# Counting tokens one job earlier, and another order of work at the end of the last two batches, with POOL taking half of one quantising

## What was changed

It moves the counting products ahead of the first product of keys (`COUNT_AFTER` 3 to 2). Between batches the two transposes of the next context go ahead of the last key sum. In the last batch's end the products out, the spreads of the reciprocals and the normalisings are interleaved in another order, the first maxima stand between normalisings, and the first addition stands ahead of the token scales. In the tail all eight wide products stand ahead of the two products down; ScalarE copies the spread scales from PSUM to SBUF (into `recip_b`, free by then); VectorE quantises tiles 0 to 3 of the last batch but one and POOL tiles 4 to 7, after VectorE's; the additions of the products down move behind the taps.

```diff
--- before.py
+++ after.py
@@ -782,7 +782,7 @@
 
         wkv, kT, v, rows, rowsT, ln_col = T["wkv"], T["kT"], T["v"], T["rows"], T["rowsT"], T["ln_col"]
         KV_JOBS = [("ctx", 0), ("ctx", 1)] + [("k", f) for f in range(PAIRS)] + [("v", f) for f in range(8)]
-        COUNT_AFTER, ROOT_AFTER, N_BEFORE_ROOT = 3, 5, 10
+        COUNT_AFTER, ROOT_AFTER, N_BEFORE_ROOT = 2, 5, 10
 
         names = ("w_in b1_in b1_turned b1_ready all_w2_in ctx_in ln_in wkv_in rows_ready kv_mm kv_copied stats_ready std_ready xn_ready turned xnT_ready "
                  "logit_mm shifted exp_done onehot_ready masks_ready count_mm slot_ready owner_ready scattered "
@@ -1237,7 +1237,7 @@
         names = ("wq_in w_in bo_in stats_ready std_ready ones_ready ctx_in lat_ready ctx_ready bo_added "
                  "pro_mm pro_act pro_dve scores exp clipped summed values evicted sums recip_ready recip_out recip_in normed wo_mm wo_added dve_own pool_own "
                  "ffn_in taps_in w_summed rows_ready tern_ready bank_written bank_read "
-                 "d_stats_ready d_std_ready xq_ready undo_spread wide_scaled centre silu top_done up_spread hq_ready tail_written tail_read pick_ready recip_spread").split()
+                 "d_stats_ready d_std_ready xq_ready undo_spread wide_scaled centre silu top_done up_spread hq_ready tail_written tail_read pick_ready recip_spread up_copied pool_scaled").split()
         S = {n: sem(n) for n in names}
 
         gathered = [sem(f"gathered{g}") for g in range(BATCH)]
@@ -1272,6 +1272,9 @@
 
             return score_ps[:, n % 4, :]
 
+        up_copy, pool_scaled = recip_b[:, 0, :], recip_b[:, 1:3, :]
+        LAST = BATCH - 1
+        POOL_FROM = HID_TILES // 2
         act2 = prob[:, 1, :, :, :].rearrange("p k m n -> p (k m) n")
 
         def act_of(b):
@@ -1289,7 +1292,6 @@
 
         XQ_AFTER = {JOB_AT["q", 5]: 0, JOB_AT["q", 6]: 1}
         TOP_AFTER, UP_AFTER = JOB_AT["k", 7], JOB_AT["v", 4]
-        DOWN_AFTER = (4, 5)
         TOTAL_AFTER = JOB_AT["ctx", 1]
         WEIGHT_AFTER = {JOB_AT["v", f]: f for f in range(8)}
 
@@ -1391,6 +1393,16 @@
                         s = pool.tensor_copy(pick[:, j, m * HD:(m + 1) * HD], ident[:, row:row + 1].broadcast_to([P, HD]))
                 s.then_inc(S["pick_ready"], 1)
                 over_batches(pool, own.over_turns(BATCH - 2, PAIRS * 2, body))
+                pool.wait_ge(S["up_copied"], 1)
+                pool.wait_ge(S["hq_ready"], (LAST - 1) * HID_TILES + POOL_FROM)
+                for n in range(POOL_FROM, HID_TILES, 2):
+                    for r in range(2):
+                        s = pool.tensor_tensor(pool_scaled[:, r, :], up_copy, act_h[:, n + r, :], ALU.mult)
+                    s.then_inc(S["pool_scaled"], 1)
+                    pool.wait_ge(S["pool_scaled"], (n - POOL_FROM) // 2 + 1)
+                    for r in range(2):
+                        s = pool.tensor_scalar(hq(n + r), pool_scaled[:, r, :], ROUND, ROUND, ALU.add, ALU.subtract).then_inc(S["hq_ready"], 1)
+                    pool.wait_ge(S["hq_ready"], (LAST - 1) * HID_TILES + n + 2)
             @block.tensor
             def _(pe):
                 def job(b, first, j):
@@ -1587,11 +1599,15 @@
                                 values(b, first, p - 1, k + 1)
                             if p == HALF_PAIRS + 2 and k == 0:
                                 key_sums(b, first, HALF_PAIRS)
+                        if p == PAIRS and not last:
+                            for j in EARLY[:DK]:
+                                job(b + 1, False, j)
                         if p and p != HALF_PAIRS + 1:
                             key_sums(b, first, p - 1)
                     if not last:
                         for j in EARLY:
-                            job(b + 1, False, j)
+                            if j >= DK:
+                                job(b + 1, False, j)
                             if first and j == TOTAL_AFTER:
                                 weights_total()
                             if first and j in WEIGHT_AFTER:
@@ -1605,14 +1621,14 @@
                     else:
                         pe.wait_ge(S["clipped"], BATCH * STEPS)
                         pe.wait_ge(S["normed"], b * PAIRS + HALF_PAIRS)
-                        for q in range(TOK_TILES):
+                        for q, after in enumerate(((), (0, 1), (2,), (3,))):
                             last_out(q, range(HALF_PAIRS))
-                        for g in range(HALF_PAIRS, PAIRS):
-                            spread_last(g)
+                            for g in after:
+                                spread_last(HALF_PAIRS + g)
                         pe.wait_ge(S["normed"], BATCH * PAIRS)
                         for q in range(TOK_TILES):
                             last_out(q, range(HALF_PAIRS, PAIRS))
-                            if q == 1:
+                            if q == 2:
                                 turn_top(b)
                         turn_spread(b, "up_spread", UP)
                     if not (first or last):
@@ -1625,8 +1641,8 @@
                 turn_spread(BATCH, "undo_spread", UNDO)
                 for f in range(HID_TILES):
                     wide(BATCH, f)
-                    if f in DOWN_AFTER:
-                        down(BATCH - 1, DOWN_AFTER.index(f))
+                for half in range(2):
+                    down(BATCH - 1, half)
                 turn_top(BATCH)
                 turn_spread(BATCH, "up_spread", UP)
                 pe.wait_ge(S["tail_read"], H + HID_TILES)
@@ -1697,6 +1713,10 @@
                     act.wait_ge(S["wide_scaled"], b * HID_TILES + (f + 1 - HID_TILES))
                     act.activation(act_of(b)[:, f, :], wide_bank(b, f), ACT.Identity, scale=taps[:, 1, f:f + 1], bias=taps[:, 3, f:f + 1]
                                    ).then_inc(S["centre"], 1)
+
+                def copy_up(b):
+                    act.wait_ge(S["bank_written"], use(b, UP) + 1)
+                    act.copy(up_copy, bank[:, :]).then_inc(S["up_copied"], 1)
 
                 def silu(b, f):
                     if b is BATCH:
@@ -1758,6 +1778,7 @@
 
                 over_batches(act, body)
                 token_root(BATCH)
+                copy_up(LAST)
                 copy_xq(BATCH)
                 copy_undo(BATCH)
                 for f in range(HID_TILES):
@@ -2000,12 +2021,12 @@
                             dve.wait_ge(S["bank_written"], use(b, UP) + 1)
                         for r in range(2):
                             s = dve.tensor_tensor(scaled[:, r, :], bank[:, :], act_of(b)[:, 2 * n + r, :], ALU.mult)
-                            if n == HID_TILES // 2 - 1 and r:
+                            if n == (HID_TILES // 4 if b is LAST else HID_TILES // 2) - 1 and r:
                                 s.then_inc(S["bank_read"], 1)
                             else:
                                 own.done(s)
                         own.wait()
-                        if n == HID_TILES // 2 - 1:
+                        if n == (HID_TILES // 4 if b is LAST else HID_TILES // 2) - 1:
                             dve.wait_ge(S["bank_read"], use(b, UP) + 1)
                         for r in range(2):
                             dve.tensor_scalar(hq(2 * n + r, act_of(b)), scaled[:, r, :], ROUND, ROUND, ALU.add, ALU.subtract).then_inc(S["hq_ready"], 1)
@@ -2076,14 +2097,15 @@
                         top_half(b, 1)
                         top_both(b)
                     if last:
-                        top_half(b, 0)
                         for g in range(HALF_PAIRS, PAIRS):
                             normalise_last(g)
+                            if g == HALF_PAIRS + 1:
+                                top_half(b, 0)
                         top_half(b, 1)
                         top_both(b)
-                        token_scales(b)
                         dve.wait_ge(S["bo_added"], BATCH)
                         add_last(0)
+                        token_scales(b)
                         add_last(1)
                         dve.wait_ge(S["wo_added"], BATCH * 2)
                         tokens_stats(BATCH)
@@ -2093,6 +2115,7 @@
                             if step == 2:
                                 dve.wait_ge(S["bank_written"], use(b, UP) + 1)
                             prepare(BATCH, step)
+                        dve.wait_ge(S["up_copied"], 1)
                         quantise(b, range(2))
                         return
                     for g in range(HALF_PAIRS, PAIRS):
@@ -2117,14 +2140,12 @@
                     if f:
                         first_tap(BATCH, f - 1)
                         last_tap(BATCH, f - 1)
-                    if f in (1, 3):
-                        quantise(BATCH - 1, range(2 + f // 2, 3 + f // 2))
-                    if f in (5, 6):
-                        add_ffn(BATCH - 1, f - 5)
                     if f == 6:
+                        add_ffn(BATCH - 1, 0)
```

(1 more changed line is left out.)

## The computation

```python
x = x + L0_xattn(layernorm(x), ctx, ctx, mask, ...)   # differential attention, 16 heads
x = x + L0_ffn(layernorm(x), ...)                     # top-1 of 8 experts, 256 -> 1024 -> 256
x = x + L1_xattn(layernorm(x), ctx, ...)              # 16 heads of 64, scores clipped at +-11
x = x + L1_ffn(x, ...)

def act_quant(x):
    scale = 127.0 / clip(max(abs(x), axis=-1), 1e-5)
    return clip(round(x * scale), -128, 127) / scale

def L1_ffn(x):                                        # w1: 1024x256, w2: 256x1024, ternary
    h = bit_linear(x, w1)                             # "wide" product of act_quant(x)
    h = depthwise_conv1d(h, conv_w, conv_b)           # 3 taps along the sequence
    h = silu(h)
    return bit_linear(h, w2)                          # product "down" of act_quant(h)
```

## Baseline

| | before |
|---|---|
| time, median of 3 | 1513.86 us (1512.31 to 1516.53) |
| profiled execution | 1508.65 us, span 1506.9 us |
| TensorE busy | 1268.1 us (84%) |
| VectorE busy | 1092.9 us (73%) |
| ScalarE busy | 867.2 us (58%) |
| POOL busy | 346.1 us (23%) |
| 1452 to 1485 us (last convolution) | PE 10.85, DVE 26.33, ACT 11.87, POOL 0.00 us busy of 33 |
| 1414 to 1442 us (end of last attention) | PE 22.50, DVE 24.21, ACT 7.66, POOL 2.92 us busy of 28 |
| 655.69 to 690.23 us (keys, values, slots) | PE 30.11, DVE 11.93, ACT 10.84, POOL 15.63 us busy of 34.54 |

### Its profile

How to read it: one execution, slowest core, us unless ns; L and a number is a source line. 1 busy time by engine, 2 the same in 40 slices (tenths; PEclk the granted TensorE clock), 3 DMA queues, 4 the chain that set the end, 5 groups by cost and what they waited for, 6 DMA issues and landing times. The chain is left out here.

```text
span 1506.9 us, 19754 instructions
## 1 busy us (share of the span) xinstructions
PE 1268.1 (84%) x6068; PEld 695.8 (46%) x6082; DVE 1092.9 (73%) x2494; ACT 867.2 (58%) x1876; POOL 346.1 (23%) x234
## 2 busy tenths in 40 slices
PE   4888988888888887598999848999999999999943
PEld 2444444444444444466999822345225522542331
DVE  5999999998999999541222257745886588667887
ACT  3989999998999999232121106532563256325521
POOL 2212200220021000021000056800770176027400
PEclk8989989998999999779999979999999999999976
DMA  7668843783377232475555350110011001100100
GB/s 223 200 204 232 210 133 133 188 223 113 127 196 222 104 122 84 135 251 180 200 172 179 136 185 1 29 29 14 1 29 29 28 0 28 28 14 1 29 0 28
DMA packets 105728, 167.37 MB, mean 111 GB/s; under 512 B 8872, under 2 KB 63224, under 8 KB 104368
## 3 DMA queue, kind: packets, MB, share of 16 engines
q1 hardware_dynamic: 100352, 158.67, 34.6%
q0 software_dynamic: 1984, 4.72, 1.0%
q10 hardware_dynamic: 3312, 3.02, 0.6%
HBM read 130.74 MB, written 10.47 MB: 94 GB/s over the span
## 5 line engine op out<-in xcount | busy, mean ns | idle before, releaser
L456 ACT ACTIVATE a_prob<-a_prob,a_neg_max 128x512 f32<-128x512 f32 x512 | 369.2, 731 | 18.9 <-DVE a_neg_max L578 18.3
L578 DVE CUSTOM_DVE_ANT_0 a_prob<-a_bank,a_mask 128x512 f32<-128x512 f32 x512 | 331.9, 675 | 1.3 <-PE a_bank L350 1.3
L350 PE MATMUL a_bank<-a_k_packed,a_q_packed 96*128 96x512 bf16 x512 | 188.5, 403 | 85.7 <-DVE a_neg_max L578 70.6
L596 DVE SCALAR_TENSOR_TENSOR a_attn<-a_prob,a_coef 128x512 f32<-128x512 f32 x256 | 198.2, 775 | 14.2 <-PE a_bank L350 10.4
L1733 ACT ACTIVATE c_prob<-c_prob 128x1024 f32<-128x1024 f32 x128 | 134.9, 1056 | 120.5 <-DVE c_prob L1859 119.9
L1859 DVE TENSOR_SCALAR c_prob<-c_scores 128x1024 f32<-128x1024 f32 x128 | 153.4, 1211 | 53.5 <-PE c_scores L1436 52.0
L359 PE MATMUL a_bank<-ident,a_attn 128*128 128x128 f32 x1024 | 166.3, 287 | 7.9 <-ACT a_attnT L464 7.5
L359 PEld LDWEIGHTS a_bank<-ident,a_attn 128*128 128x128 f32 x1024 | 125.2, 146 | 98.2 <-issue 55.9
L1383 POOL TENSOR_TENSOR c_key_sum<-c_key_sum,c_prob 128x1024 f32<-128x1024 f32 x64 | 151.9, 2374 | 8.8 <-POOL c_key_sum L1383 4.1
L464 ACT COPY a_attnT<-a_bank 128x512 f32<-128x512 f32 x256 | 149.4, 585 | 6.8 <-PE a_bank L359 6.6
L1436 PE MATMUL c_scores<-c_qT,kT 64*128 64x512 f32 x512 | 135.6, 639 | 18.8 <-DVE c_prob L1859 13.5
(11 more groups left out here) (287 smaller groups left out, 1824.0 us busy)
## 6 DMA issues: line engine op xcount, KB each, us to landing
a_mask<-in_mask_Bx16xSxS_ff_dram SPq DMA_DIRECT2D x64, 1024.0 KB, 5.5
b_w<-in_L_ffn_W_dram SPq DMA_DIRECT2D x24, 1024.0 KB, 4.8
a_k_packed<-a_part SPq DMA_DIRECT2D x96, 128.0 KB, 5.4
a_q_packed<-a_part SPq DMA_DIRECT2D x96, 128.0 KB, 5.4
b_w_all<-in_L_ffn_W_dram SPq DMA_DIRECT2D x8, 1024.0 KB, 12.1
c_recip_b<-c_recip_d SPq DMA_DIRECT2D x14, 512.0 KB, 5.6
x_sorted<-zeros SPq DMA_DIRECT2D x24, 128.0 KB, 5.6
b_x_slots<-x_sorted SPq DMA_DIRECT2D x24, 128.0 KB, 2.8
```

Of the source, the lines that this page charges most:

```text
L350: pe.matmul(score_ps[n % 4][:, :], q_packed[:, hm, q * P:(q + 1) * P], k_packed[:, hm, :], start=True, stop=True).then_inc(S["scores"], 1)
L456: act.activation(tile, tile, ACT.Exp, bias=neg_max[:, h % 2, q, m:m + 1], scale=-1.0, accum_out=row_sum[:, h % 2, m, q:q + 1]).then_inc(S[ ...
L578: dve.tensor_tensor_reduce(prob[:, h % 2, q, m, :], score_ps[(u * MAPS + m) % 4][:, :], mask[:, h % 2, q, :], -1.0, 3.0e38, ALU.add, ALU.m ...
L596: dve.scalar_tensor_tensor(out=attn[:, h % 2, q, :], in0=prob[:, h % 2, q, 1, :], scalar=coef[:, h % 2, q:q + 1], in1=prob[:, h % 2, q, 0, ...
```

## Forecast, written ahead of the run

One chain bounds each stretch: counting to slots' load in the experts' part, VectorE's last convolution in the tail. Gains of 2.8 and 9.8 us, other terms zero, sum to 12.6 us: 1513.9 to 1501.3 us, between 1496 and 1508.

## Timing with the edit

Faster: a run takes 0.64% less time than it did.

The kernel after takes 1502.8 us (median of 6, 1502.42 to 1506.08) against 1512.59 us before (median of 6): a ratio of 0.9936 with a 95% interval of 0.9922 to 0.9949, so 7.7 to 11.8 us less.

A forecast was written before the change was run, and what follows sets the result against it.

The forecast's parts named there:

- the two waits: Tail: VectorE's waits of 2.37 and 3.52 us go, because the products down no longer stand between wide products.
- POOL's passes: Tail: eight passes of half a tile cost POOL 9.6 us with waits; the product down may come 0.3 us late.
- 4.2 us of quantising: Tail: two pairs of quantising leave VectorE, each 1.28 us of scaling and 0.76 us of rounding, 4.2 us with gaps.
- the 9.8 forecast: Tail: 10.1 us off VectorE, with the product down perhaps 0.3 us late; gain 9.8 us.
- the way to the other side: Tail: POOL's passes take 3.4 us or more each or hold VectorE; about 1519 us; chance of slower 0.02.
- The counting products: Experts' part: counting one product earlier shortens the chain over slots and scatters to the slots' load; gain 2.8 us.
- Keys and values: Experts' part: they start about 1.3 us later, which TensorE's 4.43 us wait for the slots' load holds.
- The last attention's new order: Last batch: mixing products out, spreads and normalising leaves TensorE's sum of work about as it is; zero, give or take 0.5 us.
- The transposes before the key sums: Between batches: they only fill TensorE's wait, as ScalarE's SiLU or VectorE's reciprocals still hold the work; zero.

## Looking back

### Why the prediction was right, and where it missed

The forecast was 1501.3 us from 1513.9 us, 12.6 us less; measured were 1502.8 us and 9.8 us less (7.7 to 11.8). The direction and the mechanism held; one term was mis-sized, and the reason given for a small one, forecast as nothing, did not hold. The tail below is what follows the last attention: the last batch's feed-forward, with what is left of the last batch but one in it.

**The main cause** is the order of TensorE's products in the tail. The products down of the last batch but one stood between the wide products that VectorE's convolution was waiting for. TensorE in the kernel before:

```profile
1464.03 3.59 PE L1561 MATMUL d_bank<-c_w2T,c_act_h 128*128 128x256 bf16 x16 [7.58 <-DVE c_act_h L2011]
1467.42 1.06 PE L1544 MATMUL c_scores<-c_xqT,c_w1T 128*128 128x512 bf16 x2
1471.48 2.58 PE L1561 MATMUL d_bank<-c_w2T,c_act_h 128*128 128x256 bf16 x16 [3.01 <-DVE x_res L2020]
1473.85 1.91 PE L1544 MATMUL c_scores<-c_xqT,c_w1T 128*128 128x512 bf16 x4
```

L1561 is the product down and L1544 the wide product: each product down waits for VectorE, the wide product behind it waits with it, and VectorE stood idle for 2.37 and 3.52 us until the wide products came. With all wide products first, and VectorE still doing all the quantising, the stretch from the first quantising to the last maxima fell from 36.39 to 30.63 us. That is 5.76 us, close to the 5.9 us forecast for the two waits (a second trace with the old tail had 37.43 us, since a product down took 3.60 us instead of 2.58 there). That kernel took 1502.45 us in all, 0.9930 of before, no more than the full change. With the old order and POOL's help the stretch rose to 38.57 us.

**The step that missed: POOL's passes.** The forecast said that eight passes of half a tile cost POOL 9.6 us by its subtraction and cast, that VectorE had some 13 us of other work before it wanted the first product down, and so that the product might come 0.3 us late. VectorE's work was 13.3 us, as said. POOL took 12.9 us, from 1455.64 to 1468.55: the multiplications 1268 ns each against 1158, and the rounding, with two operations by a constant, 1926 ns against 1049. The product itself takes 3.59 us, and VectorE waited 3.44 us for it. So of the 4.2 us of quantising taken off VectorE only 1.0 us was a gain, and the tail's stretch fell by 6.74 us, not by 9.8. With POOL casting and not rounding, 612 ns each, POOL ended at 1463.3 us, the stretch was 3.24 us shorter (26.41 us) and VectorE's wait 0.19 us: that is the size of the miss, and with it the stretch falls by 9.98 us, about the 9.8 forecast. (At the forecast's 1049 ns a cast POOL would, by an estimate from these rows, end 1.7 us later, at 1465.0 us, still before 1465.78, when the product began behind the last wide product.) Slower passes were named as the way to the other side (3.4 us or more each, or VectorE held while they run). They did not go that far, and VectorE's taps kept their 0.75 us beside them; but in the sum the cast's price was used for an operation that no row showed on POOL.

**The counting products: right, a little low.** Forecast 2.8 us. The stretch from the one-hot cast to the slots is 2.72 or 2.73 us shorter in all five traces with the earlier counting, and that to the last expert's result 3.3 to 5.3 us; what the experts themselves add to the 2.7 us was not taken apart. Keys and values, forecast to move 1.3 us later, end 0.8 us later after the one-hot cast, so of TensorE's 4.43 us of waiting for the slots' load 0.92 us are left, and the whole 2.7 us come through, as forecast. With the counting put six products later the experts' part grew by 12.9 us and the kernel by some 9.7 us. The earlier counting alone gave 1510.4 us against 1511.7, a ratio of 0.9985 (0.9968 to 1.0003): by time alone it isn't told from nothing.

**The last attention's new order: forecast zero, give or take 0.5 us, measured 0.66 us** in all traces that have it (28.46 against 29.12 us). The forecast took TensorE's sum of work as the bound and left out a wait within it. In the kernel before, TensorE stood idle for 0.61 us between the second and the third of its last four products out, for VectorE's maxima; in after the transposing of the maxima stands one place further down and that wait is gone. TensorE's last product out ended 20.2 us after the reciprocals before (1419.28 to 1439.50) and 19.2 us after them in after (1422.77 to 1441.96), and VectorE's second addition, which had waited 0.69 us for it, waits no more. No run took this order of work apart.

**The transposes before the key sums: forecast zero; no gain, and perhaps a small loss.** From the third batch's second reciprocals to the last's both kernels take the same, 142.50 and 142.51 us. Behind the first batch the weights' total product starts 0.2 us later after the first reciprocals in all six kernels with the new order (33.02 to 33.04 us) than in the two without (32.83 and 32.85), and from the first batch's second reciprocals to the second batch's first take 118.96 to 120.55 us in the six and 118.07 and 118.54 us in the two. No run moved the transposes alone, so whether they cause this is open.

**What remains.** The three stretches, experts' part, end of the last attention and tail, give 3.55 + 0.66 + 6.74 = 10.95 us, the times 9.8 us with an interval that holds it. In the trace of after some 2.5 us of it go again where the cross attention begins: from the first addition of expert rows to the first clip it takes 33.86 us against 31.35. There POOL's addition of the bias runs into VectorE's additions of the experts' rows, as these rows show, the first two of after's timeline and the last two of before's:

```profile
889.34 3.86 DVE L1824 SCALAR_TENSOR_TENSOR x_res<-c_prob,gate,x_res 128x256 f32<-128x256 f32 x4
...
890.37 2.54 POOL L1375 TENSOR_TENSOR x_res<-x_res,c_bo 128x1024 f32<-128x1024 f32 x1
...
889.87 1.71 DVE L1803 SCALAR_TENSOR_TENSOR x_res<-c_prob,gate,x_res 128x256 f32<-128x256 f32 x4
...
891.82 2.35 POOL L1373 TENSOR_TENSOR x_res<-x_res,c_bo 128x1024 f32<-128x1024 f32 x1
```

Four additions take 3.86 us there and 1.71 us in the trace of before, where POOL's began at 891.82 us, 0.24 us after VectorE's four had ended. The kernel with the counting undone has the encounter too (3.76 us for four, 33.00 us for the stretch), and the other five kernels with all or part of the change have not (30.91 to 31.85 us). So it seems to be a matter of fractions of a microsecond between two engines and is not tied to either half of the change; how often it happens in unprofiled executions was not measured, and no run took it away. A further 1.5 us of after's trace, between the first clip and the first reciprocals (44.96 against 43.42 us), has no cause shown.

### What to carry to other kernels

Work that nobody waits for yet should not stand in the queue of the engine that feeds the critical one: moving two products behind the ones that VectorE waited for gave most of this gain and added no work to any engine. POOL's half of the quantising, on top of it, brought 1.0 us in the trace and nothing that the whole times show. Before handing work to a slower engine, price exactly the operation it will run, two operations by a constant and not a cast, and add what its consumer needs afterwards: the helper has to end earlier than the helped engine by the length of the consumer. And when parts of a change differ by less than the scatter of a kernel's time, compare stretches between fixed instructions: some repeated to hundredths of a microsecond where the whole time scattered by several. First see which do, as others scattered by 1 to 4 us.

### What the runs showed of the hardware

POOL takes 1926 ns to add and subtract a constant on 128 x 512 (fp32 to bf16), 612 ns to cast the same tile, and 1268 ns to multiply two tiles of fp32; VectorE takes 424 ns for the same rounding from SBUF (mean of eight, in the kernel where it quantises all). The cast of the same shape in the first part of the kernel takes POOL 1049 ns, for which no run has a reason.

VectorE's additions with both tensors in SBUF stand still while POOL adds in SBUF: 3.86 us for four instead of 1.71 us beside a POOL addition of 2.54 us; the longest of the four took 2566 ns, where one of them undisturbed takes 474. The Trainium skill, "SBUF — State Buffer", section "SBUF: two separate sides", says that VectorE with two inputs in SBUF and a GpSimd operation that reads SBUF exclude each other for a whole instruction; the trace agrees, with 2.15 us lost. VectorE's taps in the tail, which read one input from PSUM, kept their 0.74 and 0.75 us beside POOL's passes.
